# Router scores spread to all partitions by two transfers through HBM instead of transposes and a copy

**Profile.** How to read it: one execution, slowest core, us unless ns; L and a number is a source line. 1 busy time by engine, 2 the same in 40 slices (tenths; PEclk the granted TensorE clock), 3 DMA queues, 4 the chain that set the end, 5 groups by cost and what they waited for, 6 DMA issues and landing times. The chain is left out here.

```text
span 886.0 us, 28257 instructions
## 1 busy us (share of the span) xinstructions
PE 854.5 (96%) x11779; PEld 296.7 (33%) x11785; DVE 313.0 (35%) x918; ACT 569.5 (64%) x644; POOL 123.2 (14%) x175
## 2 busy tenths in 40 slices
PE   7999999999999999999999999999999999999774
PEld 2322232333323332334323333234323342224333
DVE  3122245321652226421553316422364214321631
ACT  3567667776677767676577766676576767786010
POOL 4100102110120102110120101101121100210010
PEclk9999999999999999999999999999999999999898
DMA  5060201120011201111011200102002000200000
GB/s 185 8 238 2 69 12 34 52 80 8 5 34 50 80 8 27 60 32 50 9 37 49 80 8 26 41 29 74 7 8 56 31 5 5 61 3 3 7 25 10
DMA packets 27577, 35.56 MB, mean 40 GB/s; under 512 B 2083, under 2 KB 24142, under 8 KB 27448
## 3 DMA queue, kind: packets, MB, share of 16 engines
q1 hardware_dynamic: 24952, 31.73, 11.4%
q0 software_dynamic: 2496, 1.98, 1.4%
HBM read 27.53 MB, written 8.93 MB: 41 GB/s over the span
## 5 line engine op out<-in xcount | busy, mean ns | idle before, releaser
L515 ACT ACTIVATE probs<-pair_bank 128x1024 f32<-128x1024 f32 x512 | 496.4, 1021 | 223.1 <-ACTq L514 221.9
L485 PE MATMUL pair_bank<-q_sb,k_sb 32*64 32x512 f32 x4096 | 291.2, 612 | 0.4 <-PEq L483 0.3
L504 PE MATMUL o_bank<-probs,va 128*32 128x512 f32 x2048 | 274.2, 604 | 1.5 <-ACT probs L515 1.1
L504 PEld LDWEIGHTS o_bank<-probs,va 128*32 128x32 f32 x2048 | 41.6, 108 | 206.3 <-issue 111.1
L485 PEld LDWEIGHTS pair_bank<-q_sb,k_sb 32*64 32x64 f32 x4096 | 62.3, 129 | 134.8 <-issue 133.4
L269 PE MATMUL m_bank<-wv_sb,ctx_in 128*32 128x256 f32 x1024 | 62.2, 380 | 0.0
L269 PE MATMUL m_bank<-ctx_in,wk_sb 128*32 128x512 f32 x480 | 61.0, 592 | 0.0
L635 DVE TENSOR_SCALAR va<-m_bank,valid 128x256 f32<-128x256 f32 x64 | 28.1, 479 | 83.0 <-DVEq L632 83.0
L591 DVE STREAM_TRANSPOSE o_blk<-o_bank 128x512 f32<-128x512 f32 x32 | 22.9, 717 | 96.5 <-DVEq L590 93.6
L269 PEld LDWEIGHTS m_bank<-wv_sb,ctx_in 128*32 128x32 f32 x1024 | 33.5, 110 | 36.0 <-issue 21.3
L269 PEld LDWEIGHTS m_bank<-hid_t,w 128*32 128x32 f32 x1392 | 39.4, 110 | 17.2 <-issue 16.3
(11 more groups left out here) (173 smaller groups left out, 605.0 us busy)
## 6 DMA issues: line engine op xcount, KB each, us to landing
ctx_in<-in_ctxT SPq DMA_DIRECT2D x7, 1024.0 KB, 5.0
x_in<-in_x SPq DMA_DIRECT2D x8, 512.0 KB, 3.9
x<-in_x SPq DMA_DIRECT2D x8, 512.0 KB, 4.5
mask_in<-in_mask SPq DMA_DIRECT2D x8, 512.0 KB, 3.9
out_dram<-base SPq DMA_DIRECT2D x8, 512.0 KB, 5.6
ctx_in<-in_ctxT SPq DMA_DIRECT2D x2, 512.0 KB, 7.5
mask_row<-in_mask SPq DMA_DIRECT2D x8, 128.0 KB, 3.9
x_tok<-in_order SPq DMA_DIRECT2D x7, 128.5 KB, 2.1
```

The costliest lines, as they stand in the source:

```text
L485: last = nc.tensor.matmul(pair_bank[pairs[r // 2]][j:j + 64, r % 2], key_tile(b, s, r)[:, j:j + 64], query_tile(b, s, r), start=True, stop ...
L504: last = nc.tensor.matmul(o_bank[32 * r:32 * r + 32], va[b % 2][:, t, HV * h:HV * h + 32], probs[s % 2][:, r], start=(t == 0), stop=(t == ...
L515: nc.scalar.activation(probs[s % 2][:, 2 * e:2 * e + 2, :], pair_bank[p][:], ACT.Exp, scale=HD ** -0.5).then_inc(s_free[p], 1)
```

**Old kernel.**

| | before |
|---|---|
| median of 3 runs (lowest to highest) | 887.46 us (884.89 to 889.46) |
| the profiled execution: its time, its span | 887.79 us, 886.0 us |
| TensorE products busy | 854.5 us, 96% of the span |
| ScalarE busy | 569.5 us, 64% |
| VectorE busy | 313.0 us, 35% |
| GpSimd busy | 123.2 us, 14% |
| DMA, mean over the span | 40 GB/s |
| granted TensorE clock, mean | 0.992 |

**Task.**

```python
x = x + xattn(layernorm(x), ctx, ctx, mask)        # softmax(q k^T / 4) v, then w_o
y = layernorm(x)
scores = y @ w_router                               # one score per token
_, idx = top_k(scores, 128)                         # of 512 tokens
x_sel = take(y, idx)
h = rmsnorm(x_sel, g1)
q, k, v = split(h @ W_qkv.T)
x_attn = causal_attention(q, k, v) @ W_out.T
h2 = rmsnorm(x_sel + x_attn, g2)
x_ff = silu(h2 @ W1.T) * (h2 @ W2.T) @ W3.T
out = x + y.at[idx].set(x_sel + x_attn + x_ff)
```

**Modification.** For items 0 to 6 (handled in the loop at b = 1 to 7) the four transposes of the broadcast scores and the ScalarE copy into `all_scores` are gone. SyncE stores the scores, [128, 4], to an HBM tensor of 512 values in order of tokens, waits for that store, and loads the 512 values into every partition of `all_scores`. `order0` waits for this load. In SyncE's program both transfers stand behind `load_x(b + 2)`. In VectorE's list `order1` moves from before to behind `norm0`. The last item keeps the transposes.

```diff
--- before.py
+++ after.py
@@ -51,18 +51,18 @@
 
 FS_STEP = 17
 PE_SLOT = [("P", "K00:1", 0, False), ("F", "wo0", 1, False), ("F", "wo1", 2, False), ("P", "V0", 3, True),
-           ("P", "K11:0", 4, False), ("P", "K11:1", 5, False), ("F", "spread", 6, False), ("P", "xT0", 7, False), ("P", "xT1", 8, False),
+           ("P", "K11:0", 4, False), ("P", "K11:1", 5, False), ("P", "xT0", 7, False), ("P", "xT1", 8, False),
            ("P", "Q0:0", 9, False), ("P", "Q0:1", 10, False), ("P", "V1", 11, False), ("P", "Q1:0", 12, False), ("P", "Q1:1", 13, False),
            ("F", "hidT", 14, False), ("F", "q", 15, False), ("F", "k", 16, False), ("F", "v", FS_STEP, False),
            ("F", "fs", FS_STEP, False), ("P", "V2", FS_STEP, False), ("P", "K01:0", 18, False), ("P", "K01:1", 19, False),
            ("F", "pv", 20, False), ("P", "V3", 21, False), ("F", "wout", 22, False), ("P", "K10", 23, False), ("F", "hid2T", 24, False),
            ("F", "u0", 25, False), ("F", "w0", 26, False), ("F", "u1", 27, False), ("F", "w1", 28, False),
            ("F", "down:0", 29, False), ("F", "down:1", 30, False), ("X", "K00:0", 31, False)]
-ACT_SLOT = [("P", "K00", 0), ("P", "K11", 5), ("F", "spread", 6), ("P", "xT0", 7), ("P", "xT1", 8), ("F", "hidT", 14),
+ACT_SLOT = [("P", "K00", 0), ("P", "K11", 5), ("P", "xT0", 7), ("P", "xT1", 8), ("F", "hidT", 14),
             ("F", "v", FS_STEP), ("F", "fs", FS_STEP), ("P", "K01", 19), ("P", "differ", 21), ("P", "K10", 23), ("F", "hid2T", 24),
             ("F", "u0", 25), ("F", "u1", 27)]
 DVE_ORDER = [("A", "norm3"), ("F", "wo0"), ("F", "wo1"), ("P", "V0"), ("F", "y"), ("P", "stats"), ("P", "xn"), ("F", "order0"),
-             ("F", "order1"), ("N", "norm0"), ("F", "order2"), ("F", "order3"), ("P", "Q0"), ("P", "V1"), ("F", "selected"), ("P", "Q1"),
+             ("N", "norm0"), ("F", "order1"), ("F", "order2"), ("F", "order3"), ("P", "Q0"), ("P", "V1"), ("F", "selected"), ("P", "Q1"),
              ("F", "base"), ("F", "q"), ("N", "norm1a"), ("F", "k"), ("N", "norm1b"), ("P", "V2"), ("F", "pv"), ("P", "V3"), ("F", "wout"),
              ("N", "norm2"), ("F", "u0"), ("F", "w0"), ("F", "u1"), ("F", "w1"), ("F", "down")]
 
@@ -168,6 +168,7 @@
         x_sel = x_tok[:, 0:D]
         place = [sb(f"place{t}", [P, 1], I32) for t in range(QT)]
         in_order = nc.dram_tensor("in_order", [CAP, D + 1], F32, kind="Internal").ap()
+        score_row = nc.dram_tensor("score_row", [S], F32, kind="Internal").ap()
         x_res = sb("x_res", [P, D])
         squares = sb("squares", [P, D])
         ms = sb("ms", [P, 4])
@@ -212,6 +213,7 @@
         var2_ready, rstd2_ready = sem("var2_ready"), sem("rstd2_ready")
         score_ready, all_ready, sel_ready, added, add_done = (
             sem("score_ready"), sem("all_ready"), sem("sel_ready"), sem("added"), sem("add_done"))
+        score_stored, spread_in = sem("score_stored"), sem("spread_in")
         place_ready, rows_placed, xtok_in = sem("place_ready"), sem("rows_placed"), sem("xtok_in")
         ms_ready, rms_ready, hid_ready, hidT_sb = sem("ms_ready"), sem("rms_ready"), sem("hid_ready"), sem("hidT_sb")
         v_s_ready, kq_sb, pf_ready, pf_causal = sem("v_s_ready"), sem("kq_sb"), sem("pf_ready"), sem("pf_causal")
@@ -248,6 +250,16 @@
             sp.wait_ge(base_ready, 1)
             sp.sem_inc(base_ready, -1)
             sp.dma_start(out[b].rearrange("(t p) d -> p t d", p=P), base[:]).then_inc(base_stored, 16)
+
+        def spread_scores(sp):
+
+            sp.wait_ge(score_ready, 1)
+            sp.sem_inc(score_ready, -1)
+            sp.dma_start(score_row.rearrange("(t p) -> p t", p=P), score[:],
+                         allow_slow_non_contiguous=True).then_inc(score_stored, 16)
+            sp.wait_ge(score_stored, 16)
+            sp.sem_inc(score_stored, -16)
+            sp.dma_start(all_scores[:], score_row.partition_broadcast(P)).then_inc(spread_in, 16)
 
         def load_selected(sp, n):
 
@@ -719,8 +731,12 @@
 
                 note = put if stage[0:5] == "order" else select
 
+
                 others = all_scores[:] if i == MISC else bank[i]
-                if t == 0 and i == MISC:
+                if t == 0 and note is put:
+                    dve.wait_ge(spread_in, 16)
+                    dve.sem_inc(spread_in, -16)
+                elif t == 0 and i == MISC:
                     dve.wait_ge(all_ready, 1)
                     dve.sem_inc(all_ready, -1)
                 elif t == 0:
@@ -979,6 +995,7 @@
                     if b + 2 < B:
                         load_x(sp, b + 2)
                     if b > 0:
+                        spread_scores(sp)
                         load_selected(sp, b - 1)
                         load_residual(sp, b)
                         store(sp, b - 1)
```

**Predicted.** TensorE, 96% busy, was taken to bound the kernel; 5 passes x (5.0 + 0.5 - 0.4) - 2 x 0.4 = +25 us gave 912 us, range 899 to 927.

**After the run.** The kernel now needs 9.4% more time.

| | before | changed |
|---|---|---|
| median (lowest to highest), 8 runs each | 887.99 us (884.89 to 890.43) | 971.65 us (970.26 to 973.48) |
| ratio, 95% interval | | 1.0943 (1.0923 to 1.0963) |
| profiled execution: span | 886.0 us | 970.5 us |
| TensorE products busy | 854.5 us | 869.6 us |
| granted TensorE clock, mean | 0.992 | 0.951 |

The kernel became 9.4% slower, 84 us, where +25 us (912 us, range 899 to 927) had been forecast.

What follows compares the result with a forecast made beforehand.

Steps and rivals of the forecast that it cites:

- The chain: Passes 1 to 5: transfers issued behind the x load, `order0` waits, `o_bank`'s transpose moves from 246.38 to about 251.9, value products wait.
- the store's time: Scores' store to HBM: 512 packets of 4 bytes, if packets set its time, add some 2 us after the x load.
- the load to all partitions: Second transfer, starting once the store has landed at 248.2: `x_tok`'s 2.1 us and some reaction, landing near 250.7.
- the 5 us forecast: TensorE's value products, waiting for the transpose that frees `o_bank`: some 5 us lost in each of 5 passes, nothing recovers it.
- Passes 6 and 7: No x load ahead, so transfers start when the scores are ready; these passes only gain, 2 x 0.4 us.
- the clock: TensorE's granted clock behind idle stretches: the prediction had no term for it.
- The gain: One step of each pass b = 1 to 7: 0.65 us of transposes gone, 0.4 us of it counted, 2.8 us in all.
- The 0.5 us for a late Q0 copy: The Q0 copy, now behind three divisions, may add 0.5 us in each of 5 passes.

**Why the forecast of +25 us was wrong, and what cost 84 us.**

**The main cause.** The ranks need the scores of all tokens on every partition, and the scores came too late for a VectorE that works in order: `order0`, the first of its four comparisons of the scores, had to wait; the transpose that frees `o_bank` stands behind it; and TensorE, which bounds this kernel, stood idle for 70.1 us in seven passes and was busy 15.1 us longer besides. Two delays make the scores late. The store of 512 pieces of 4 bytes held the second transfer back for 9 to 10.6 us, where the same 2 KB as one row took 1.2 us; and in five passes the store was issued 6.0 to 6.4 us after the scores were ready, since SyncE had put it behind the load of x. With the transfers alone moved ahead of the x load, the kernel took 936.3 us, with 33.1 us of TensorE's waits left. With the store alone made one row (of weights in place of scores, and the transposes kept for the ranks), it took 918.4 us in its one execution, with 18.4 us left. With both, and the same wait in place, it took 887.1 us, against 886.9 before, and TensorE no longer waited for `o_bank`.

Point by point:

- *The chain was right.* The prediction said that the x load stands ahead of the transfers in SyncE's program, that `order0` waits, that the transpose of `o_bank` waits behind it, and that TensorE's value products wait for that. The trace shows each link. With `order0` moved behind the transpose too, TensorE's value products started on time, and the wait moved to `m_bank`, which VectorE frees behind the comparisons: 46.3 us ahead of the V projections, 950.2 us in one execution.
- *The step that failed: the store's time.* The prediction priced the store by its packets, 2 us on top of the x load ahead of it, so that in pass 2 the second transfer would go out 5.9 us after the x load's issue. It went out 10.1 us after it (255.86 to 265.98 us). The packets themselves were as quick as assumed, done about 1.3 us after the issue in pass 7, where no x load stood ahead; it was the completion that came 7.7 us later. Counting packets prices the engines' work, not the time to the semaphore. The Trainium skill, "DMA: Bandwidth & Descriptors", Specifications, says that below 512 B a transfer is done by read-modify-write. The same page's section "Anatomy of one DMA — SWDGE (gpsimd) path", which follows a transfer issued by GpSimd and not by SyncE as here, says that the semaphore update cannot come before the target memory has confirmed the last byte, and that HBM is the heaviest target. That the completion came after the packets agrees with the second. Neither alone gives the 7.7 us: 128 pieces of 16 bytes, also below 512 B, had the next transfer issued after 1.5 and 2.5 us, and one row to the same HBM tensor after 1.2 us.
- *A second term too small: the load to all partitions.* It was put at the 2.1 us of `x_tok`, the load of the selected rows, and some reaction, 2.5 us in all. From its issue to `order0` it took 5.2 us. It fills 256 KB, twice as much as `x_tok`, and it landed later behind the 4 byte store (median 4.8 us) than behind the one-row store (3.2 us).
- These two terms make 4.2 + 2.7 = 6.9 us more wait than the 5 us forecast, 11.9 us, and 12.05 us were measured in pass 2.
- *Passes 6 and 7, which load no x ahead, were called gainers.* With a store of 9 us and more they lost too: TensorE waited 3.5 and 8.8 us for `o_bank` there. This was the same error in the store's time: with the one-row store it did not wait there.
- *A term put at nothing: the clock.* Behind the idle stretches the granted clock was at its lower level. In pass 2 it was 0.51 over 4 us, with value products of 1.94 us where 1.06 is usual, which is 2.3 us more in three groups of products. Over the program TensorE's busy time rose by 15.1 us although 4.6 us of transposes had gone, so this term is near 20 us.
- *The gain was small, as said, and smaller:* in pass 2, from the start of step 6 to that of step 9, 7.64 us in place of 7.88. So 0.24 us came from 0.65 us of transposes, where 0.4 us had been counted. ScalarE stood idle for only 0.20 to 0.45 us between its instructions there.
- *The 0.5 us for a late Q0 copy did not come:* in pass 2 the copy started at 280.44, right after its products, as the comparisons had ended at 277.8.
- *The sum beside the spans:* waits of 70.1 us in place of 25, nothing in place of 2.5 us for the Q0 copies, and 15.1 us more of busy time in place of 2.8 us less. That is 85.2 us where 24.7 had been added up; the spans differ by 84.5.

**What stays open.** Why the 4 byte store completes late: the size of the pieces, their number and the order of their addresses changed together between the runs. When the transfers were made but waited for only at the pass's end, 4 us stayed (891.3 us), in passes 1, 2 and 5. There the load of the selected rows was issued 2.2 to 3.1 us later after the last score than before. In pass 3 it came 2.3 us later at no loss, and with both delays gone 2.7 us later in one pass at no loss, so lateness of that size does not explain it; a disturbance of GpSimd's scatters was not isolated. In pass 6 of the changed kernel ScalarE also had a gap of 2.8 us ahead of a copy whose input was ready, and its cause was not sought. No run had both quick transfers and the transposes gone, since neither quick store puts the scores in the order of the tokens; so whether the change can gain anything was not measured.

**What to carry to other kernels.**

Price a transfer by the time from its issue to its completion in the form that it will have, and where the next transfer waits for it, count both in full: a store of 4 byte pieces to HBM can take 9 us with its packets done in 1.3. Before an in-order engine is given a wait, look at what stands behind it in its list, here the release of the PSUM bank `o_bank` (memory for TensorE's sums) that the bounding engine needs, and at what stands ahead of the transfer in the issuing engine's program. A change that can win 0.24 us per pass on the bounding engine is not worth a wait that is longer than the slack in front of that release, and a price for the wait has to count what the engine loses to the lower clock behind it.

**What the runs showed of the hardware that was not expected.**

- A 2 KB store from SBUF to HBM held the next transfer back for 8.0 to 10.6 us as 512 pieces of 4 bytes, 1.5 and 2.5 us as 128 of 16 bytes, 1.2 us as one row, each with nothing ahead of it. With an x load of 512 KB ahead it was 8.3 to 11.1 us for the first, which is nearly the same, and some 2 us more for the others (3.7 to 4.0 and 3.3 to 3.5 us).
- The same 256 KB load to 128 partitions landed in 3.2 to 5.4 us behind the 4 byte store (medians 4.4 to 4.8 in four runs), and in 3.0 to 3.3 us behind the one-row store (median 3.2 in two).
- In pass 2, after 12 us without products, TensorE's granted clock was 0.51 over the 4 us in which they started again, and 1.00 after that. Behind the wait of only 3.5 us in pass 6 the value products took 1.94 us too.
